# Weight loads on two queues, and chunk 0's first sum rolled inside the weight setup

## The edit

The halves of W3 and W2 are issued by two queues, SyncE's and ScalarE's. The columns of W_out and W1 go from ScalarE's queue to GpSimd's. TensorE's roll of chunk 0's CC comes before the fourth bank of q, and VectorE's product AC of chunk 0 before it copies that bank. The copy of the long rows goes from GpSimd to VectorE. ScalarE's squares of granule 0 and its copies of the banks change order; the full square comes after ac_high. GpSimd casts granule 1's x before it waits for sym. In chunk 0, all_rest(CC) and chunk 1's first roll come ahead of the products of DD and AC.

```diff
@@ -192,6 +192,8 @@
         def flat(t):
             return t.rearrange("p a b -> p (a b)")
+        w3_dram, w2_dram = W3.rearrange("o h m -> o (h m)"), W2.rearrange("o h m -> o (h m)")
         idle = z_lo[:, 1, AD, 0:BANK]
         block = ctx.enter_context(nc.Block())
@@ -220,11 +222,9 @@
                     sp.dma_start(stack[FIELDS * k:FIELDS * (k + 1), g, :].bitcast(F32),
                                  parts[FIELDS * g:FIELDS * (g + 1), slot, k, :]).then_inc(stack_in[g], 16)
-            w3_dram, w2_dram = W3.rearrange("o h m -> o (h m)"), W2.rearrange("o h m -> o (h m)")
-            for half, some in enumerate((up, down)):
-                sp.dma_start(w3_sb[some, :], w3_dram[:, half * MM:(half + 1) * MM]).then_inc(w3_in[half], 16)
-            for half, some in enumerate((up, down)):
-                sp.dma_start(w2_sb[some, :], w2_dram[:, half * MM:(half + 1) * MM]).then_inc(w2_in[half], 16)
+            sp.dma_start(w3_sb[up, :], w3_dram[:, 0:MM]).then_inc(w3_in[0], 16)
+            sp.dma_start(w2_sb[up, :], w2_dram[:, 0:MM]).then_inc(w2_in[0], 16)
             for some, landed in ((slice(0, FIELDS), first_x_in), (slice(FIELDS, P), x0_in)):
                 sp.dma_start(x_cols(0).rearrange("p (j d) -> p j d", d=EMB)[some], x_dram[0][some]).then_inc(landed, 16)
@@ -274,6 +274,12 @@
         @block.gpsimd
         def _(pool):
+            for some in (up, down):
+                pool.dma_start(w3_col[some, :], W_out[2 * UNITS:3 * UNITS, :]).then_inc(w3_col_in, 16)
+            for some in (up, down):
+                pool.dma_start(v_w2[some, WIDE:WIDE + 1], W_out[UNITS:2 * UNITS, :]).then_inc(w2_col_in, 16)
+            pool.dma_start(w1_sb.rearrange("p r c -> p (r c)"), W1.rearrange("o h m -> o (h m)")).then_inc(w1_in, 16)
             pool.dma_start(picks[:].rearrange("p a b -> p (a b)"), picks_in).then_inc(cols_late_in, 16)
             pool.dma_start(cols[0:UNITS, 3:4], b2.rearrange("(p o) -> p o", o=1)).then_inc(cols_late_in, 16)
             pool.dma_start(cols[UNITS:P, 3:4], b3.rearrange("(p o) -> p o", o=1)).then_inc(cols_late_in, 16)
@@ -319,17 +325,11 @@
             pool.wait_ge(x0_hi_done, 1)
             nc.gpsimd.tensor_tensor(parts[:, 0, 1, :].bitcast(F32R), x_cols(0), parts[:, 0, 0, :],
                                     ALU.subtract).then_inc(x_lo_done, 1)
-            pool.wait_ge(x_lo_done, 1)
-            pool.wait_ge(g_copied, 2)
-            pool.wait_ge(g_copied_low, 2)
-            nc.gpsimd.tensor_copy(rows[down, FIELDS:WIDE, 0:WIDE], rows[down, 0:HALF, 0:WIDE]).then_inc(long_g, 1)
-            pool.wait_ge(long_g, 1)
+            pool.wait_ge(x_in, 16)
+            nc.gpsimd.tensor_copy(parts[:, 1, 0, :].bitcast(F32R), x_cols(1)).then_inc(x_hi_done, 1)
             pool.wait_ge(sym_done, 6)
             sq_low(0, 0)
-            pool.wait_ge(x_in, 16)
-            nc.gpsimd.tensor_copy(parts[:, 1, 0, :].bitcast(F32R), x_cols(1)).then_inc(x_hi_done, 1)
             low_of(0, 0, AC)
             low_of(0, 0, AD)
             x_low(1, 1)
@@ -352,11 +352,8 @@
         @block.scalar
         def _(act):
-            for some in (up, down):
-                act.dma_start(w3_col[some, :], W_out[2 * UNITS:3 * UNITS, :]).then_inc(w3_col_in, 16)
-            act.dma_start(w1_sb.rearrange("p r c -> p (r c)"), W1.rearrange("o h m -> o (h m)")).then_inc(w1_in, 16)
-            for some in (up, down):
-                act.dma_start(v_w2[some, WIDE:WIDE + 1], W_out[UNITS:2 * UNITS, :]).then_inc(w2_col_in, 16)
+            act.dma_start(w3_sb[down, :], w3_dram[:, MM:2 * MM]).then_inc(w3_in[1], 16)
+            act.dma_start(w2_sb[down, :], w2_dram[:, MM:2 * MM]).then_inc(w2_in[1], 16)
             act.dma_start(rolls_f[:, 2 * P:], rolls_in[:, 2 * P:]).then_inc(first_rolls_in, 16)
             act.dma_start(turns[:, MIX, :], turns_in[:, 0:P]).then_inc(mix_in, 16)
             act.dma_start(rolls_f[up, 0:2 * P], rolls_in[up, 0:2 * P]).then_inc(rolls_in_sb, 16)
@@ -401,9 +398,6 @@
                 some = slice(at, at + FIELDS)
                 nc.scalar.activation(v_w2[some, 0:FIELDS], v_psum[FIELDS:UNITS, 1, :, 0], ACT.Copy).then_inc(v_copied_low, 1)
                 nc.scalar.activation(v_w2[some, FIELDS:WIDE], v_psum[FIELDS:UNITS, 1, 0:HALF, 0], ACT.Copy).then_inc(v_copied_low, 1)
-            act.wait_ge(first_x_in, 16)
-            act.wait_ge(x0_in, 16)
-            square_high(0, 0)
             def q_weights(bank):
@@ -415,23 +409,25 @@
                                      g_psum[some, bank, :, WIDE].unsqueeze(1).to_broadcast((FIELDS, 2, G_FIELDS)),
                                      ACT.Copy).then_inc(linear_done, 1)
-            square_full(0, 0)
             q_weights(0)
             act.wait_ge(mix_in, 16)
             nc.scalar.activation(turns[:, MIX_HALF, :], turns[:, MIX, :], ACT.Copy, scale=0.5).then_inc(half_ready, 1)
-            for bank in range(1, G_BANKS):
-                q_weights(bank)
-            act.wait_ge(c_rolled, 1)
+            q_weights(1)
+            act.wait_ge(first_x_in, 16)
+            act.wait_ge(x0_in, 16)
+            square_high(0, 0)
+            q_weights(2)
+            q_weights(3)
+            act.wait_ge(ac_done, 1)
             nc.scalar.activation(z_hi[:, 0, CC, :], flat(sums[:, CC, :, :]), ACT.Square).then_inc(cc_hi, 1)
+            nc.scalar.activation(flat(sums[:, CC, :, :]), flat(sums[:, CC, :, :]), ACT.Square).then_inc(cc_full, 1)
             act.wait_ge(first_turned, 1)
             nc.scalar.activation(w_hi[:, CC, :], acc[:, 3, 0:P], ACT.Copy).then_inc(first_hi, 1)
             act.wait_ge(d_rolled, 1)
             nc.scalar.activation(z_hi[:, 0, DD, :], flat(sums[:, DD, :, :]), ACT.Square).then_inc(dd_hi, 1)
-            act.wait_ge(ac_done, 1)
-            nc.scalar.activation(flat(sums[:, CC, :, :]), flat(sums[:, CC, :, :]), ACT.Square).then_inc(cc_full, 1)
             ac_high(0, 0, True)
+            square_full(0, 0)
             act.wait_ge(first_ready, 1)
             nc.scalar.activation(w_sq[:, CC, :], acc[:, 3, 0:P], ACT.Copy).then_inc(sq_copied, 1)
@@ -538,12 +534,19 @@
             some = slice(UNITS + FIELDS, P)
             for bank in range(G_BANKS):
+                if bank == G_BANKS - 1:
+                    product(0, 0, 0, 0, AC, True)
                 dve.wait_ge(g_done, bank + 1)
                 nc.vector.tensor_copy(rows[some, G_FIELDS * bank:G_FIELDS * (bank + 1), 0:WIDE],
                                       g_psum_low[some, bank, :, 0:WIDE]).then_inc(g_copied_low, 1)
                 nc.vector.tensor_copy(low[some, 0:2, G_FIELDS * bank:G_FIELDS * (bank + 1)],
                                       g_psum_low[some, bank, :, WIDE].unsqueeze(1).to_broadcast((FIELDS, 2, G_FIELDS))
                                       ).then_inc(linear_done_low, 1)
+                if bank == 2:
+                    dve.wait_ge(g_copied, 2)
+                    dve.wait_ge(g_copied_low, 2)
+                    nc.vector.tensor_copy(rows[down, FIELDS:WIDE, 0:WIDE], rows[down, 0:HALF, 0:WIDE]).then_inc(long_g, 1)
             def both_orders(to, base, distances):
                 nc.vector.tensor_tensor(to, pair_weights(base, distances, False), pair_weights(base, distances, True),
@@ -564,16 +567,14 @@
             nc.vector.tensor_tensor(sym[:, 7, 0:wrap], sym[:, 7, 0:wrap], eight[:, BASE:], ALU.subtract).then_inc(sym_done, 1)
             nc.vector.tensor_tensor(sym[:, 7, wrap:], sym[:, 7, wrap:], eight[:, 0:BASE], ALU.subtract).then_inc(sym_done, 1)
-            dve.wait_ge(cc_hi, 1)
-            product(0, 0, 0, 0, AC, True)
             dve.wait_ge(first_hi, 1)
             nc.vector.tensor_tensor(w_lo[:, CC, :], acc[:, 3, 0:P], w_hi[:, CC, :].bitcast(F32), ALU.subtract).then_inc(first_ready, 1)
+            square_low(0, 0, CC)
             dve.wait_ge(rest_turned, 1)
             nc.vector.tensor_copy(flat(w_hi[:, DD:, :]), acc[:, 2, P:]).then_inc(rest_hi, 1)
             dve.wait_ge(rest_hi, 1)
             nc.vector.tensor_tensor(flat(w_lo[:, DD:, :]), acc[:, 2, P:], flat(w_hi[:, DD:, :]).bitcast(F32),
                                     ALU.subtract).then_inc(rest_ready, 1)
-            square_low(0, 0, CC)
             dve.wait_ge(dd_hi, 1)
             product(0, 0, 0, 0, AD, True)
@@ -648,7 +649,23 @@
             pe.wait_ge(v_copied_low, 4)
             for half in range(2):
                 pe.wait_ge(w2_in[half], 16)
+            def first_roll(n, t):
+                for h in range(HALVES):
+                    k = HALVES * t + h
+                    some = slice(FIELDS * k, FIELDS * (k + 1))
+                    mm = nc.tensor.matmul(sums[:, t, h, :], rolls_f[some, 2 * P:], x_rep[some, n, h * BANK:(h + 1) * BANK],
+                                          start=True, stop=True)
+                mm.then_inc(c_rolled if t == CC else d_rolled, 1)
             for bank in range(G_BANKS):
+                if bank == G_BANKS - 1:
+                    pe.wait_ge(first_rolls_in, 16)
```

(26 more changed lines are left out.)

## What the kernel has to compute

```python
def _cin_layer(W, b, xk, x0):
    return jnp.einsum('ohm,bhd,bmd->bod', W, xk, x0) + b[None, :, None]
h1 = _cin_layer(W1, b1, x0, x0)
h2 = _cin_layer(W2, b2, h1, x0)
h3 = _cin_layer(W3, b3, h2, x0)
stacked = jnp.concatenate([h1, h2, h3], axis=1)   # 64 units each
return stacked.sum(axis=2) @ W_out + b_out
```

## Where the time went without the edit

| | |
|---|---|
| median of 3 runs | 263.66 us (263.62 to 264.87) |
| profiled execution, its span | 263.68 us, 261.6 us |
| TensorE matmul busy | 249.3 us (95%) |
| GpSimd, ScalarE, VectorE busy | 231.2, 214.5, 204.2 us |
| v products start | 7.04 us |
| q products start, after a wait for w2's column | 11.76 us |
| q banks copied by VectorE, start | 13.33, 14.64, 15.82, 16.73 us |
| first copy of x_rep issued | 11.99 us |
| sym starts on VectorE | 17.80 us |
| chunk 0's first product with weights | 21.46 us |
| ScalarE full square of granule 0, end | 15.26 us |
| ScalarE operation of 128x1024, start to next start | 0.92 to 0.95 us |
| GpSimd subtraction of 128x1024 | 2.4 us |

### Profiler output for the unedited kernel

How to read it: one execution, slowest core, us unless ns; L and a number is a source line. 1 busy time by engine, 2 the same in 40 slices (tenths; PEclk the granted TensorE clock), 3 DMA queues, 4 the chain that set the end, 5 groups by cost and what they waited for, 6 DMA issues and landing times.

```text
span 261.6 us, 4157 instructions
## 1 busy us (share of the span) xinstructions
PE 249.3 (95%) x1324; PEld 204.4 (78%) x1324; DVE 204.2 (78%) x222; ACT 214.5 (82%) x239; POOL 231.2 (88%) x129
## 2 busy tenths in 40 slices
PE   0798999999999999999999999999999999999995
PEld 0775778788888888888888888888888888888884
DVE  1067887789887888789987888788897888888892
ACT  0379897988899888998899888998899888788762
POOL 6368999999989998999989998999989998777880
PEclk9999999999999999999999999999999999999999
DMA  5888994789888987685768577785764576600000
GB/s 140 175 202 212 207 233 115 181 196 206 194 202 201 236 197 180 152 194 128 170 146 194 126 176 160 172 201 130 171 149 109 122 176 147 154 3 0 0 0 0
DMA packets 30431, 39.61 MB, mean 151 GB/s; under 512 B 21440, under 2 KB 21904, under 8 KB 30416
## 3 DMA queue, kind: packets, MB, share of 16 engines
q1 hardware_dynamic: 29424, 38.95, 65.0%
q10 hardware_dynamic: 768, 0.46, 0.8%
q0 software_dynamic: 224, 0.01, 0.1%
HBM read 5.85 MB, written 0.00 MB: 22 GB/s over the span
## 4 chain that ended last, share of the span: by engine, by line
PE 82%; POOL 3%; DVE 3%; ACT 2%; issue 1%; DMA 1%; DVEq 0%; SPq 0%; ACTq 0%
PE acc L735 21%; PE acc L736 21%; PE acc L739 20%; PE sums L629 10%; PE acc L730 5%; PE acc L729 5%; POOL z_lo L305 1%; DVE z L516 1%; ACT sums L382 1%; POOL parts L293 1%; DMA stack<-parts 1%; ACT z_hi L381 1%; DVE uv_sum L615 1%; DVE sym L549 0%; PE sums L665 0%
## 5 line engine op out<-in xcount | busy, mean ns | idle before, releaser
L305 POOL TENSOR_TENSOR z_lo<-z,z_hi 128x1024 fp32r<-128x1024 f32 x64 | 154.1, 2412 | 14.0 <-ACT z_hi L388 11.1
L521 DVE TENSOR_TENSOR z_lo<-sums,z_hi 128x1024 fp32r<-128x1024 f32 x64 | 78.1, 1220 | 32.6 <-ACT sums L382 32.6
L735 PE MATMUL acc<-z_hi,w_hi 128*128 128x512 f32 x256 | 99.8, 390 | 0.5 <-DVE w_lo L570 0.5
L736 PE MATMUL acc<-z_hi,w_lo 128*128 128x512 f32 x256 | 99.6, 389 | 0.0
L381 ACT ACTIVATE z_hi<-sums 128x1024 fp32r<-128x1024 f32 x62 | 63.7, 1028 | 26.6 <-DVE z L516 26.5
L516 DVE TENSOR_TENSOR z<-sums,x_rep 128x1024 f32<-128x1024 f32 x64 | 77.9, 1218 | 5.9 <-PE sums L629 3.9
L739 PE MATMUL acc<-z_lo,w_hi 128*128 128x512 f32 x256 | 79.1, 389 | 0.0
L382 ACT ACTIVATE sums<-sums 128x1024 f32<-128x1024 f32 x62 | 63.4, 1023 | 0.0
L735 PEld LDWEIGHTS acc<-z_hi,w_hi 128*128 128x128 f32 x256 | 48.0, 188 | 10.9 <-DVE w_lo L570 0.7
L736 PEld LDWEIGHTS acc<-z_hi,w_lo 128*128 128x128 f32 x256 | 48.1, 188 | 10.0
L739 PEld LDWEIGHTS acc<-z_lo,w_hi 128*128 128x128 f32 x256 | 48.0, 188 | 9.9
(11 more groups left out here) (95 smaller groups left out, 136.1 us busy)
## 6 DMA issues: line engine op xcount, KB each, us to landing
x_rep<-x_all SPq DMA_DIRECT2D x128, 128.0 KB, 2.3
stack<-parts SPq DMA_DIRECT2D x128, 128.0 KB, 2.3
x_all<-x SPq DMA_DIRECT2D x7, 512.0 KB, 4.0
x_all<-W SPq DMA_DIRECT2D x4, 256.0 KB, 6.2
x_all<-x SPq DMA_DIRECT2D x1, 384.0 KB, 8.9
z<-W ACTq DMA_DIRECT2D x1, 256.0 KB, 6.4
x_all<-x SPq DMA_DIRECT2D x1, 128.0 KB, 8.4
rolls_f<-rolls_in ACTq DMA_DIRECT2D x2, 64.0 KB, 8.2
```

Source lines behind the costliest of these rows:

```text
L305: nc.gpsimd.tensor_tensor(z_lo[:, s, t, :], z[:, s, t - AC, :], z_hi[:, s, t, :].bitcast(F32), ALU.subtract).then_inc(LO[t], 1)
L521: nc.vector.tensor_tensor(z_lo[:, s, t, :], flat(sums[:, t, :, :]), z_hi[:, s, t, :].bitcast(F32), ALU.subtract).then_inc(LO[t], 1)
L735: nc.tensor.matmul(out(h), w_hi[:, t, :], cut, start=start, stop=False)
L736: nc.tensor.matmul(out(h), w_lo[:, t, :], cut, start=False, stop=False)
```

## Timing with the edit

Run time went up by 1.1%.

The changed kernel takes 267.27 us (266.85 to 268.61, 6 runs) where the kernel before takes 264.22 us (263.62 to 264.87, 6 runs): a ratio of 1.0114, interval 1.0084 to 1.0143. The forecast was 263.7 us, between 262.3 and 264.9. Executions more than 1.5% slower than the fastest of the same kernel are left out of all ratios. The profiled execution has 267.22 us with a span of 265.3 us, 3.7 us more than before, and a granted clock of 1.0.

A forecast was written before the change was run, and what follows sets the result against it. TensorE was taken to bound the kernel, its roll at 47.77 us waiting on GpSimd's subtractions. The front's roughly 1 us gain would be lost there and the roll come 0.1 us later: 263.7 us, between 262.3 and 264.9.

The forecast's parts named there:

- the roll behind stack: TensorE's roll at 47.77 us, released by the transfer of stack's last quarter after GpSimd's subtraction; forecast 0.1 us later.
- The gain of the front: Setup before the first big product: v products, q products and that product about 1 us earlier, lost at TensorE's roll.
- The late copies of x: Copies of x arriving late for the first roll would push the time to 264.7 us; slower had chance 0.11.
- The product ahead of sym: VectorE's 1.22 us product leaves the stretch from sym to w_lo and stands before sym, which starts about 17.9 as before.

## Afterwards

### Why the prediction was wrong

**The main cause.** The new order of the engines in the setup loses the time, and the part of it that the runs isolate is the late full square of ScalarE. GpSimd works through a row of nine subtractions of 2.4 us, and its last link feeds the transfer that releases a roll of TensorE. What lies behind that roll is of one length: in all eleven profiled executions the span ends 213.8 us after its start. The row needs the full square. Before, that square was done at 15.3 us and the row began at 20.1, behind sym (the weights that VectorE forms); the change puts the square behind the bank copies and five other operations, where it ends at 25.5, and the row begins at 25.65. The roll moves from 47.77 to 51.45, and the span grows by the same 3.7 us.

Two things add up in these 3.7 us. The v products started 1.86 us later, and from them to the roll it took 1.82 us longer, with the late square on that path. Moved alone in the kernel before, the square made the row and the roll 4.2 us later and raised the time by 1.67% (1.10 to 2.24), a part of it by a wait of 2.5 us and a lower clock that the changed kernel does not have. In the changed order its price is smaller. With the loads as before, putting the square early again gave back 0.57 points (1.0112 to 1.0055), about half of the loss. The two intervals overlap at their ends (1.0076 to 1.0149 and 1.0009 to 1.0101), but of ten executions each, seven with the square early took 266.04 us or less and eight with it late 267.15 us or more. With the changed loads it gave back 0.34 points (1.0114 to 1.0080), and with the columns on ScalarE's queue 0.36 points (1.0100 to 1.0064), neither resolved by itself; in the profiles of this last pair it is 1.1 us between the v products and the roll. What stays, 0.55 to 0.80%, is not the square.

**Which half of the change.** The new order with the old loads took 1.0112 of the time before (1.0076 to 1.0149), as much as the whole change. The new loads with the old order took 1.0023 (0.9994 to 1.0052), not resolved from nothing. So the order is enough for the loss, and the loads add at most half a per cent.

Point by point:

- **That the roll behind stack sets the end** was right. The spans differ by 3.7 us and so does this roll, and from it to the end TensorE hardly waits.
- **That GpSimd's row starts with the full square, and its length,** were right: 25.8 us from its start to the roll were measured, 25.9 us were forecast (22.0 to 47.9).
- **The step that failed is the start of that row**, forecast at 22.0 and measured at 25.65. Its first term, that the v products would begin about 1 us before 7.04 and the q products near 10.5, had the wrong sign: 8.90 and 13.53. The prediction timed W3, which was indeed there by 5.5 us, and left out that the products need the column as well; those two loads of 0.2 KB landed 4.5 and 6.9 us after issue. That is 3.0 of the 3.65 us. The other 0.6 us is the mis-sized way from the q products to the start of GpSimd's row, 12.1 us where 11.5 was counted. But the late start alone does not make the loss: with the q products at 11.76 as before, the row would start at 23.9 and the roll stand near 49.7 (an estimate, 11.76 + 12.1 + 25.8), still 1.9 us late.
- **The gain of the front.** It was counted as real and lost only at the roll. No run with the new loads had it: six profiles with two queues start the v products between 7.99 and 8.90, five with W3 on one queue stood at 6.21, 6.65, 7.04, 8.71 and 8.75. The Trainium skill, "DMA: Bandwidth & Descriptors", Issuing engines are not separate DMA queues, says that loads issued by different engines run on the same 16 DMA engines and interleave, so that issuing from several saves only issue time. The trace agrees: the columns were late on ScalarE's queue behind W3 as well (5.7 and 6.5 us), and when they went ahead of it (2.4 and 4.9 us) a half of W3 came at 8.6 instead. But with W3 on one queue the v products waited for it until 8.71 and 8.75 us in two profiles, so the second queue is not shown to be what made the start late.
- **That an early front would help if it came** was also wrong for this order. With the new order, the old loads and W3 in at 6.2 us, the q products started at 10.87, near the forecast 10.5. But the rolled sum inside q's banks waited 1.06 us for x_rep, sym started at 19.27 and not at 17.9, TensorE's granted clock fell to 0.50, its 1.2 GHz level, from 19 to 25 us, and GpSimd's row started at 26.25. The late copies of x were priced at 1 us and as unlikely; the slower clock behind such a wait was not in the sum at all.
- **The product ahead of sym** did what was counted: it left the stretch between sym and w_lo and put as much ahead of sym. From the q products to w_lo it was 9.36 us before and 9.52 us after.

**The balance of the risks.** The sum gave the late square 0.1 us, since the row that it starts became 1.9 us shorter. That offset is real (25.8 us from the row's start to the roll, where it had been 27.7), but the square's new place left no slack: a later or slower setup moves the start of the row, where before the square had been ready 4.8 us ahead of it. The range should have been open to the slow side for this reason.

**What stays open.** With the square early the new order still took 1.0055 to 1.0080 of the time before. The traces point at the rolled sum that now stands inside q's banks. It waited for x_rep in three profiles, with the v products at 6.21, 7.99 and 8.75 us, and started at 16.08, 16.38 and 16.50 us each time: the copies of x set its start, not the weights. In the first and the last of them sym follows 3.19 us behind it, at 19.27 and 19.69, where the kernel before, with its rolled sums behind all of q's banks, started sym at 17.80. So an early landing of the weights, which helps the order before, is lost in the new one. That would be 1.5 us and more, about the size of what stays. It agrees with the fastest executions: 264.93 us with the square early and the loads as before, 263.16 us for the kernel before in the same call. With the v products at 8.7 to 8.8 us and an undisturbed clock the two orders are alike (40.4 and 40.55 us to the roll with the square early, 40.99 us in the order before). Beside this, some executions show a lower mean clock and 2 us and more on top, but one of the kernel before with the new loads had such a stretch too. No run took the wait for x_rep away, so this part is only argued.

### What to carry to other kernels

Before an operation is moved behind others to let them go first, ask what starts with it: an operation with slack at its own place may be the head of a long row on another engine, and then its new end is passed on, less what the row would have waited for anyway. When a start waits for several loads, time the one that lands last, tiny ones included; a second queue brought no start before 7.99 us in six profiles, where one queue had given 7.04 in the kernel before. Work that is pulled ahead into a setup brings its own inputs' landing times with it, and if TensorE has to wait for them in there, the stretch behind may run at the lower clock.

### What the runs showed that was not expected

- The two loads of the v column, 256 bytes each in 64 pieces of 4 bytes, took 2.4 to 4.9 us to land when ScalarE issued them ahead of everything on its queue, and 4.3 to 6.9 us behind a half of W3 there or from GpSimd's queue.
- W3 landed at very different times in profiles of kernels with the same loads, those of before: the v products that it released started at 6.21, 6.65, 7.04 and 8.75 us.
- q's banks followed one another on VectorE every 1.31 us in some profiles (14.82, 16.13 and 17.44 with the columns first) and every 0.93 us in others (14.51, 15.44 and 16.37 with the order alone and the square early), both with a granted clock of 1.00 in the records. That is 1 us of difference in the front, which nothing in these runs explains.
